# One linear-attention block with an MLP of 2.75 tiles: the short last parts of two chunks share matmuls, and two orders of work change

### What is the reference?

```python
h = _rms(x, attn_norm_w)                          # rows of 128
q, k, v = h @ Wq, h @ Wk, h @ Wv
glog = log_sigmoid(h @ Wgk1 @ Wgk2 + bgk2) / 16.0
o = _gla_chunk(q, k, v, glog, 4)                  # causal, 4 heads
o = _rms(o, gnorm_w) * silu(h @ Wg)
x2 = o @ Wo + x
n = _rms(x2, mlp_norm_w)
mlp = silu(n @ W_gate) * (n @ W_up) @ W_down      # W_gate, W_up: 128x352; W_down: 352x128
y = _layernorm(x + x2 + mlp)
bw = alpha * sign(w)                              # for w1 (512x128) and w2 (128x512)
out = _layernorm(y + gelu(y @ bw1.T + b1) @ bw2.T + b2)
```

### Which lines change?

The MLP's last part of 96 channels is laid out anew. Its gate matmul takes the 96 gate channels and 32 of the up channels in one weight tile of 128 columns (w_mix; one layout for even chunks, one for odd). The other 64 up channels are a weight tile of 64 columns (w_ups); for two neighbouring chunks these are two matmuls that write rows 0 to 63 and 64 to 127 of one bank. The parts run in the order (0,0) (0,1) (0,2) (1,2) (1,0) (1,1) for each pair of chunks. SiLU and the product of such a mixed part are two instructions each, of 64 and of 32 rows. act_mix and the last parts of w_down are of 128 rows with zeros. Beside it, two of the squares of chunk 1 move ahead of the first scaling of x on VectorE; root_o of chunk 3 moves ahead of the squares of x2 of chunk 2 on ScalarE; the copy of nT of chunk 1 moves from ScalarE to VectorE; sign1 is made and transposed earlier.

```diff
+        items = [(c + a, j) for c in range(0, NC, 2) for a, j in ((0, 0), (0, 1), (0, 2), (1, 2), (1, 0), (1, 1))]
+        plain = [k for k, (c, j) in enumerate(items) if j < 2]
+        ups = [k for k, (c, j) in enumerate(items) if j < 2 or c % 2 == 0]
...
+            pool.memset(w_down[:, 2:4, :], 0.0).then_inc(S["down_zero"], 1)
+            pool.memset(act_mix[:, :, :], 0.0).then_inc(S["mix_zero"], 1)
...
+            def gate(k):
+                c, j = items[k]
...
+                if k >= 2 and items[k - 2][1] == 2:
+                    pe.wait_ge(S["act_ok"], k - 1)
+                elif k >= 2:
+                    pe.wait_ge(S["gates_ok"], k - 1)
+                w = w_gu[:, j * P:(j + 1) * P] if j < 2 else w_mix[:, (c % 2) * P:(c % 2 + 1) * P]
+                pe.matmul(gate_ps[k % 2], w, nT[:, c, :], start=True, stop=True).then_inc(S["gate_pe"], 1)
+            def up(k):
...
+                pe.wait_ge(S["nT_ok"], c + 2)
+                pe.matmul(up_bank(k)[0:half, :], w_ups[:, :], nT[:, c, :], start=True, stop=True)
+                pe.matmul(up_bank(k)[half:P, :], w_ups[:, :], nT[:, c + 1, :],
                           start=True, stop=True).then_inc(S["up_pe"], 1)
...
+            def gate_up(k):
+                gate(k)
+                if k in ups:
+                    up(k)
...
             for n in range(4, NC * NI):
+                if n == NI + 1:
+                    turn_sign1()
                 down(n - 2)
-                if n == 2 * NI - 1:
-                    turn_sign1()
...
+            def silu(k):
...
+                elif c % 2 == 0:
+                    act.activation(gate_s[0:half, k % 2, :], g[0:half, :], ACT.Silu)
+                    act.activation(gate_s[IR:P, k % 2, :], g[half:IR, :], ACT.Silu).then_inc(S["gates_ok"], 1)
...
+            root_o(NC - 1)
             squares_x2(NC - 2)
             root_x2(NC - 2)
-            root_o(NC - 1)
-            copy_nT(1)
...
             copy_nT(NC - 2)
+            make_sign1()
             squares_x2(NC - 1)
...
-                dve.tensor_scalar(w_gu[:, :], gu_in[:, :], mnw[:, 0:1], None, ALU.mult).then_inc(S["w_gu_ok"], 1)
+                dve.tensor_scalar(w_gu[:, :].rearrange("p (a i) -> p a i", a=2),
+                                  gu_in[:, :].rearrange("p (a i) -> p a i", a=2)[:, :, 0:IB], m, None, ALU.mult)
+                for even, odd, src in ((0, P + half, g_in[:, HP:IR]), (half, P + HP, g_in[:, 0:HP]),
+                                       (IR, P, u_in[:, 0:HP])):
+                    dve.tensor_scalar(w_mix[:, even:even + src.shape[1]], src, m, None, ALU.mult)
+                    dve.tensor_scalar(w_mix[:, odd:odd + src.shape[1]], src, m, None, ALU.mult)
+                dve.tensor_scalar(w_ups[:, :], u_in[:, HP:IR], m, None, ALU.mult).then_inc(S["w_gu_ok"], 1)
...
+            squares_x(1, 0, TB)
             scale_x(0, 0, TB)
             scale_x(0, TB, TC - 1)
-            squares_x(1, 0, TC)
+            squares_x(1, TB, TC)
...
+            dve.wait_ge(S["nT_pe"], 2)
+            dve.tensor_copy(nT[:, 1, :], nT_ps(1)).then_inc(S["nT_ok"], 1)
             normed(NC - 1)
...
+            def gated_up(k):
...
+                dve.tensor_tensor(act_mix[wide, c % 2, :], up_bank(k)[wide, :], gate_s[wide, k % 2, :], ALU.mult)
+                dve.tensor_tensor(act_mix[slim, c % 2, :], gate_ps[k % 2][slim, :], gate_s[slim, k % 2, :], ALU.mult)\
+                    .then_inc(S["act_ok"], 1)
```

More of the change, by code:

```diff
@@ L39, in gla_block_and_binary_ffn @@
     NF = HF // P
-    IW = [min(P, I - j * P) for j in range(NI)]
+    IB = 2 * P
+    IR = I - IB
     VZ = DV + DK
@@ L46, in gla_block_and_binary_ffn @@
     assert T == TB * P and D == P and DV == P and H * HP == P and E == HP and 2 * HD == HP
+    assert NI == 3 and IR == P - HP
     assert TB * VZ <= 512 and CH == 512 and H == 4 and SC == 2 and NC == 4
@@ L128, in gla_block_and_binary_ffn @@
         w_o = sb("w_o", [P, D])
-        w_gu = sb("w_gu", [P, 2 * I])
-        w_down = sb("w_down", [P, NI, D])
+        w_gu = sb("w_gu", [P, 2 * IB])
+        w_mix = sb("w_mix", [P, 2 * P])
+        w_ups = sb("w_ups", [P, half])
+        w_down = sb("w_down", [P, NI + 1, D])
         sign1 = sb("sign1", [P, NF, D])
@@ L168, in gla_block_and_binary_ffn @@
         act_T = sb("act_T", [P, 3, CH])
+        act_mix = sb("act_mix", [P, 2, CH])
         ln_in = sb("ln_in", [P, 2, TC, D])
@@ L203, in gla_block_and_binary_ffn @@
             S[name] = sem(name)
-        for name in ("gate_pe", "up_pe", "gates_ok", "act_ok", "down_pe", "t1_ok", "st1_ok", "mv1_ok", "ve1_ok",
+        for name in ("down_zero", "mix_zero", "gate_pe", "up_pe", "gates_ok", "act_ok", "down_pe", "t1_ok", "st1_ok", "mv1_ok", "ve1_ok",
                      "rs1_ok", "y_ok", "yb_ok"):
@@ L221, in halves, with up_of, up_bank, last_of_up @@
             return slice(a * TB * P, (a + 1) * TB * P)
+        items = [(c + a, j) for c in range(0, NC, 2) for a, j in ((0, 0), (0, 1), (0, 2), (1, 2), (1, 0), (1, 1))]
+        plain = [k for k, (c, j) in enumerate(items) if j < 2]
+        ups = [k for k, (c, j) in enumerate(items) if j < 2 or c % 2 == 0]
+        def up_of(k):
+            return ups.index(k if k in ups else k - 1)
+        def up_bank(k):
+            return up_ps[up_of(k) % 2]
+        def last_of_up(v):
+            k = ups[v]
+            return k + 1 if items[k][1] == 2 else k
         steps2 = [(c, 0, TC) for c in range(NC - 1)] + [(NC - 1, t, t + 1) for t in range(TC)]
@@ L255, in _ @@
             sp.dma_start(mnw[:, :], mlp_norm_w.rearrange("(p a) -> p a", a=1)).then_inc(mlp_w_in, 16)
-            for j in range(NI):
-                sp.dma_start(w_down[0:IW[j], j, :], W_down[j * P:j * P + IW[j], :]).then_inc(down_w_in, 16)
+            for j in range(2):
+                sp.dma_start(w_down[:, j, :], W_down[j * P:(j + 1) * P, :]).then_inc(down_w_in, 16)
+            sp.wait_ge(S["down_zero"], 1)
+            sp.dma_start(w_down[0:half, 2, :], W_down[IB + HP:I, :]).then_inc(down_w_in, 16)
+            sp.dma_start(w_down[IR:P, 2, :], W_down[IB:IB + HP, :]).then_inc(down_w_in, 16)
+            sp.dma_start(w_down[0:HP, 3, :], W_down[IB:IB + HP, :]).then_inc(down_w_in, 16)
+            sp.dma_start(w_down[half:P, 3, :], W_down[IB + HP:I, :]).then_inc(down_w_in, 16)
             for c in range(1, NC):
@@ L525, in turn_bin2 @@
                 ins.then_inc(S["bin2T_ps"], 1)
-            def gate(n):
-                c, j = divmod(n, NI)
-                if n == 0:
+            def gate(k):
+                c, j = items[k]
+                if k == 0:
                     pe.wait_ge(S["w_gu_ok"], 1)
@@ L532, in gate @@
                     pe.wait_ge(S["raw_ok"], HALVES * NC)
[L533 to L544, removed]
-                          start=True, stop=True).then_inc(S["up_pe"], 1)
@@ L547, in gate_up @@
[L547 to L555, removed]
+                pe.wait_ge(S["nT_ok"], c + 1)
+                if k >= 2 and items[k - 2][1] == 2:
+                    pe.wait_ge(S["act_ok"], k - 1)
+                elif k >= 2:
+                    pe.wait_ge(S["gates_ok"], k - 1)
@@ new lines, in gate @@
+                w = w_gu[:, j * P:(j + 1) * P] if j < 2 else w_mix[:, (c % 2) * P:(c % 2 + 1) * P]
+                pe.matmul(gate_ps[k % 2], w, nT[:, c, :], start=True, stop=True).then_inc(S["gate_pe"], 1)
+            def up(k):
+                c, j = items[k]
+                v = up_of(k)
+                if v >= 2:
+                    pe.wait_ge(S["act_ok"], last_of_up(v - 2) + 1)
+                if j < 2:
+                    pe.matmul(up_bank(k), w_gu[:, IB + j * P:IB + (j + 1) * P], nT[:, c, :],
+                              start=True, stop=True).then_inc(S["up_pe"], 1)
+                    return
+                pe.wait_ge(S["nT_ok"], c + 2)
+                pe.matmul(up_bank(k)[0:half, :], w_ups[:, :], nT[:, c, :], start=True, stop=True)
+                pe.matmul(up_bank(k)[half:P, :], w_ups[:, :], nT[:, c + 1, :],
+                          start=True, stop=True).then_inc(S["up_pe"], 1)
@@ L556, in down @@
+            def gate_up(k):
+                gate(k)
+                if k in ups:
+                    up(k)
+            def down(k):
+                c, j = items[k]
+                pe.wait_ge(S["act_ok"], k + 1)
+                if k == 0:
+                    pe.wait_ge(down_w_in, 16 * (NI + 3))
                     pe.wait_ge(S["osq_ok"], NC)
                     pe.wait_ge(S["ogs_ok"], NC)
-                if n == NI:
+                if k == NI:
                     pe.wait_ge(S["oln_ok"], NC)
-                if j == 0 and c >= 2:
+                if k % NI == 0 and c >= 2:
@@ L561, in down @@
                     pe.wait_ge(S["t1_ok"], c - 1)
+                a = act_T[:, plain.index(k) % 3, :] if j < 2 else act_mix[:, c % 2, :]
                 for t in range(TC):
-                    ins = pe.matmul(down_ps[c % 2][:, cols(t)], act_T[0:IW[j], n % 3, cols(t)],
```

(49 more changed lines are left out.)

### Where does the old version spend its time?

One profiled execution on the slowest core, in us unless ns is written; L12 is line 12 of the kernel. 1 busy time (PEld: TensorE's weight loads), 2 busy tenths in 40 slices (PEclk: granted clock), 3 DMA queues, 4 the chain that ended last, 5 costly groups with the idle time before them and its releaser, 6 DMA issues.

```text
span 111.8 us, 2326 instructions
## 1 busy us (share of the span) xinstructions
PE 104.7 (94%) x805; PEld 78.9 (71%) x805; DVE 75.0 (67%) x265; ACT 62.9 (56%) x125; POOL 40.4 (36%) x75
## 2 busy tenths in 40 slices
PE   6968999999999999999999999999999999999950
PEld 6846589586567677854567676666669999999940
DVE  2889819996494949462675775486398475756892
ACT  4754688872483786949671172323367656555450
POOL 6656000013040343233059946045035563030371
PEclk9999999999999999999999999999999999999997
DMA  2875610001210000000000000000000000302006
GB/s 60 245 181 189 177 42 0 6 12 35 52 36 12 3 6 0 0 0 0 6 0 3 0 0 0 9 0 0 0 0 0 0 6 0 94 0 75 19 3 185
DMA packets 7514, 4.07 MB, mean 36 GB/s; under 512 B 1840, under 2 KB 7056, under 8 KB 7504
## 3 DMA queue, kind: packets, MB, share of 16 engines
q1 hardware_dynamic: 6752, 3.73, 12.5%
q10 hardware_dynamic: 752, 0.21, 0.8%
HBM read 2.49 MB, written 1.05 MB: 32 GB/s over the span
## 4 chain that ended last, share of the span: by engine, by line
PE 84%; DVE 7%; POOL 4%; issue 2%; POOLq 1%; DVEq 0%
PE banks L563 10%; PE banks L603 10%; PE banks L537 9%; PE banks L544 9%; PE banks L390 5%; PE banks L468 4%; PE banks L445 4%; PE banks L406 4%; PE banks L498 3%; PE banks L589 3%; PE banks L591 3%; PE banks L416 3%; PE banks L486 3%; PE banks L379 2%; PE banks L476 2%; POOL x_rs L291 2%
## 5 line engine op out<-in xcount | busy, mean ns | idle before, releaser
L851 ACT ACTIVATE hid<-banks,b_col,alpha 128x512 f32<-128x512 f32 x16 | 12.2, 776 | 7.6 <-PE banks L591 7.6
L563 PEld LDWEIGHTS banks<-w_down,act_T 128*128 128x128 f32 (+1 forms) x96 | 12.5, 192 | 5.0 <-issue 4.4
L821 ACT ACTIVATE gate_s<-banks 128x512 f32<-128x512 f32 (+1 forms) x12 | 7.0, 594 | 15.7 <-PE banks L537 15.7
L1141 DVE TENSOR_TENSOR act_T<-banks,gate_s 128x512 f32<-128x512 f32 (+1 forms) x12 | 8.2, 687 | 10.7 <-PE banks L544 9.0
L299 POOL TENSOR_SCALAR_AFFINE_SELECT att<-att 128x256 f32<-128x256 f32 x16 | 5.9, 407 | 25.5 <-ACT att L778 25.5
L603 PEld LDWEIGHTS banks<-bin2T,hid 128*128 128x128 f32 x96 | 12.4, 191 | 0.9
L603 PE MATMUL banks<-bin2T,hid 128*128 128x128 f32 x96 | 12.7, 275 | 0.0
L563 PE MATMUL banks<-w_down,act_T 128*128 128x128 f32 (+1 forms) x96 | 12.5, 275 | 0.0
L537 PE MATMUL banks<-nT,w_gu 128*128 128x512 f32 (+1 forms) x24 | 12.3, 596 | 0.0
L544 PE MATMUL banks<-nT,w_gu 128*128 128x512 f32 (+1 forms) x24 | 12.3, 592 | 0.0
L352 POOL TENSOR_TENSOR ln_rs<-ln_ve,minus_half 128x1 f32<-128x1 f32 (+1 forms) x7 | 5.3, 754 | 11.9 <-DVE ln_ve L1194 11.8
(11 more groups left out here) (137 smaller groups left out, 227.7 us busy)
## 6 DMA issues: line engine op xcount, KB each, us to landing
xs<-_attn_hidden_states_dram SPq DMA_DIRECT2D x8, 128.0 KB, 3.3
out_dram<-xh SPq DMA_DIRECT2D x3, 256.0 KB, 2.3
w_in<-in_L_ffn_w_dram SPq DMA_DIRECT2D x2, 256.0 KB, 3.5
k_up<-qk SPq DMA_DIRECT2D x12, 32.0 KB, 2.0
out_dram<-xh SPq DMA_DIRECT2D x3, 64.0 KB, 1.8
gu_in<-in_L_attn_W_gate_dram SPq DMA_DIRECT2D x1, 176.0 KB, 3.1
gu_in<-in_L_attn_W_up_dram SPq DMA_DIRECT2D x1, 176.0 KB, 3.1
w_down<-in_L_attn_W_down_dram SPq DMA_DIRECT2D x2, 64.0 KB, 2.5
```

Source lines behind the costliest of these rows:

```text
L563: ins = pe.matmul(down_ps[c % 2][:, cols(t)], act_T[0:IW[j], n % 3, cols(t)], w_down[0:IW[j], j, :], start=(j == 0 and t == 0), stop=(j == ...
L821: act.activation(gate_s[0:IW[j], n % 2, :], gate_ps[n % 2][0:IW[j], :], ACT.Silu)\
L851: act.activation(hid[:, n % 4, :], hid_ps[n % 3], ACT.Gelu, bias=b1_col[:, j:j + 1], scale=alpha1[:, j:j + 1]).then_inc(S["hid_ok"], 1)
L1141: dve.tensor_tensor(act_T[0:IW[j], n % 3, :], up_ps[n % 2][0:IW[j], :], gate_s[0:IW[j], n % 2, :], ALU.mult).then_inc(S["act_ok"], 1)
```

### How long did it take before?

| | before |
|---|---|
| median of 3 runs | 113.92 us (113.91 to 114.74) |
| profiled execution, its own time | 113.87 us |
| its span in the profile | 111.8 us |
| busy TensorE (PE), VectorE (DVE) | 104.7 us (94%), 75.0 us (67%) |
| busy ScalarE (ACT), GpSimd (POOL) | 62.9 us (56%), 40.4 us (36%) |
| chain that ended last | PE 84%, DVE 7%, POOL 4%, issue 2% |
| granted clock of TensorE | 0.994 |

### What was predicted before the run?

From the attention on, TensorE was taken as the bound, as long as ScalarE and VectorE keep up. Sum: 113.92 - 1.72 (projections) + 0.6 (stalls) - 0.3 (start) = 112.5 us, range 111.6 to 113.7.

### Did it help?

Faster: a run takes 0.61% less time than it did.

| | before | after |
|---|---|---|
| median of 12 runs | 113.93 us (113.91 to 114.74) | 113.32 us (113.00 to 113.98) |
| after / before | | 0.9939, 95% interval 0.9919 to 0.9959 |
| profiled execution, its own time | 113.87 us | 113.55 us |
| its span | 111.8 us | 111.8 us |
| busy PE, DVE | 104.7, 75.0 us | 105.8, 80.1 us |

The change saves 0.61 us; 1.4 us were forecast. Ten of the twelve runs of the kernel before lie within 0.03 us of each other, those of the changed kernel spread over 1 us, so one profile of it is not enough to explain its median.

What follows compares the result with a forecast made beforehand.

Steps and rivals of the forecast that it cites:

- One projection less per pair of chunks: MLP last parts on TensorE: two 64-column matmuls side by side cost one projection, so one falls away per pair, saving 1.72 us.
- Stalls of 0.6 us for the doubled SiLU and product: MLP mixed parts: 2.56 us from gate to product against 2.61 us of TensorE cover; 0.3 us stall per pair allowed.
- 0.3 us from the squares of x: Start of the kernel: filling VectorE's 0.41 us idle gap, after which TensorE waits 0.35 us for chunk 1, returns about 0.3 us.
- The order of root_o and the scalings of weights: New root_o order and seven small weight scalings: counted as nothing, because they lie beside a busy TensorE.
- The strongest way to no gain: MLP: 64-column matmuls run in turn, saving nothing; 0.6 us stall per mixed part, four times: 116.0 us; no own chance given.

### Why was the prediction wrong?

The main cause: the change clears the pad rows of act_mix and w_down on GpSimd just when VectorE scales chunk 3 of x. One of VectorE's scalings then takes 1.19 us in place of 0.28, and TensorE gets chunk 3 late. Those two clearings alone, added to the kernel before, cost 0.64 us (114.53 against 113.89 us); with the clearing some 3 us later, where VectorE is idle, the whole change takes 112.42 us in place of 113.32. The prediction forecast 112.5 us: its sum describes the change without this collision. That the sum comes so near to 112.42 is partly luck, as two of its terms were too large and nearly cancel.

- **The step that failed is a term that the sum left out.** The prediction went through the projections, SiLU, the squares and the scalings of weights, and said nothing of the two clearings, which stand in the diff. They run on an engine that is busy a third of the time, and no computation needs their result before the MLP; yet they took 0.64 us from the path. The Trainium skill, "SBUF — State Buffer", section "Who interferes with whom", says that VectorE and GpSimd share a pair of SBUF ports, that a tensor_scalar can run in a two-port mode which takes this pair, and that the engine that issues first has it for the whole instruction while the other is blocked. The traces agree: the scaling takes 0.28 us alone, 1.19 us beside a clearing of 0.95 us. The runs show that the two collide; that it is over a port, no row shows.
- **One projection less per pair of chunks, 1.72 us: right in kind, too large.** The prediction let two 64-column matmuls side by side cost as much as one projection. They do run side by side, but the pair takes 0.99 us, not 0.86, and the full-width down projection behind it 1.09 us, not 0.89: 0.33 us per pair that were not in the sum. The prediction took the concurrency from the attention's 32-column matmuls and did not read the matmuls behind them, where the price of leaving that layout already stood: eight records of 128 columns take 0.89 us behind others of 128 columns, and 1.09 us behind the 32-column ones. The Trainium skill, "TensorEngine Tiling (Array Packing)", section "Key Properties", says that a change of the tiling mode drains the engine; the 0.20 us on the next matmuls agree with it.
- **Stalls of 0.6 us for the doubled SiLU and product: nearly absent.** The mixed part's instructions are as many and as long as forecast (2 x 0.59 and 2 x 0.69 us). But the prediction gave TensorE only 2.61 us of other work to cover them (one up, one down and one gate projection). Between a mixed gate and its down projection the chain after has 3.04 to 4.29 us, with transposes and further projections in between. Of the four down projections that need a mixed part only the first took longer, 0.97 us in place of 0.89; its product is done 0.25 us before TensorE has finished the transposes ahead of it, and its weight loads start right behind the product. The two errors nearly cancel: 1.72 less 0.66 less about 0.1 leaves the 0.95 us that the chain shows for the MLP, where the prediction had 1.72 less 0.6.
- **0.3 us from the squares of x, moved into the 0.41 us in which VectorE waits for the first root: about right.** The squares alone, moved in the kernel before, took its median from 113.89 to 113.48 us, but three of twelve runs lay above 114.5 us, so that the interval of the ratio (0.9951 to 1.0012) includes no change. Moved in the changed kernel they returned 0.27 us (113.59 to 113.32), and 0.33 us with the clearing later (112.75 to 112.42).
- **The order of root_o and the scalings of weights counted as nothing: the traces agree.** With the squares put back and the clearing later, the chain starts the projections of chunks 1 to 3 at 14.92 us as before. The scalings of weights come onto its chain at 29.53 us, but the attention's matmuls behind them start at 33.02 us, and at 33.01 before. The first gate that waits for a SiLU starts at 54.05 us, and at 54.11 before. No run takes either of the two alone.
- **The strongest way to no gain named the wrong cost.** It had the two 64-column matmuls run one after the other and the doubled SiLU and product stall TensorE by 0.6 us per mixed part (116.0 us); neither is in the trace.

What stays open is how the rest adds up to the median. 1.14 us for the change without the moved squares and without the collision, 0.41 for the squares and 0.64 back make 0.91 us, and the changed kernel's best runs reach that (113.00 us), but its median shows 0.61. Two things differ between profiled executions. One is TensorE's pace at the start: in the profiled execution of the changed kernel (113.55 us) TensorE ran at half pace up to 10.1 us and set the start itself, so that the moved squares returned nothing there; in the six others it was at full pace by 4.7 to 6.9 us. The other is the end: from the start of the last scaling of output rows on VectorE to the end of the execution it takes 4.41 to 4.70 us in the four profiled kernels with the new layout, and 4.55 to 4.60 us in the three without it. How often either happens was not measured. The end also bears on what moving the clearing seems to return beyond 0.64 us: with the squares put back, the profiled executions with the early and with the later clearing differ by 0.66 us up to that scaling and by 0.29 us behind it.

### What carries over to other kernels?

That GpSimd is idle does not make a clearing on it free: look at what VectorE does in the same microsecond, and put the clearing where VectorE waits. Where rows of a kernel are taken as proof that a layout is fast, read the rows behind them too: what it costs to leave the layout stands there. Go through a diff instruction by instruction, the pads and zeros too, and ask of each which engine it can hold up. A single profile can hide such a loss behind another one of the same execution, so take the part that is in doubt alone, added to the kernel before.

### What did the runs show of the hardware?

- TensorE's pace at the start differs between executions of the same instructions. In the profiled execution of the changed kernel four matmul records of 128 columns took 0.85 us at 4.67 us, 0.21 us each, and four of the same size took 0.44 us at 12.09, 0.11 each. That is the lower and the upper of its two levels, 1.2 and 2.4 GHz; it had been busy without a gap since 1.10 us and rose at about 10.1 us. In the kernel before it had risen by 4.7 us. In the other five it was at full pace by 6.9 us. The profile's column of the granted clock reads 1.00 through all of this, so here only the durations tell.
- The last output transfers are issued more slowly in the four profiled kernels with the new layout: SyncE takes 2.17 to 2.38 us for four of them, against 1.90 to 1.91 us in the three without it. In just those four, one packet of the instruction queue (here the changed kernel's, from 104 us to the end) falls into that stretch:

```profile
q14 instruction: 1, 0.01, 0.3%
```

  The time outside the span is about 2.1 us in the three and fell to 1.7 to 1.8 us in the four, so that part of the loss does not reach the total. Whether the packet is the cause was not tried.
